# The warming matmuls behind the first projection, run over 64 rows each in alternate row tiles and banks

## The diff under test

The eight warming matmuls behind the first projection become fourteen. Each of them has 64 rows of the identity on both sides instead of 128, and the same 512 columns; even ones use rows 0 to 63 and bank 1, odd ones rows 64 to 127 and bank 5. All other warming matmuls stay as they were.

```diff
+ROW_TILE = 64
...
+def warm_row_tiles(chip, pe, banks, n):
+
+    for i in range(n):
+        rows = slice(ROW_TILE * (i % 2), ROW_TILE * (i % 2 + 1))
+        pe.matmul(chip.psum[banks[i % 2]][:, :], chip.identb[rows, :],
+                  chip.identb[rows, :].unsqueeze(1).to_broadcast([ROW_TILE, CHUNK // P, P]), start=True, stop=True)
...
-        FIRST_WARM, LOAD_WARM, COPY_WARM = 4, 8, 1
+        FIRST_WARM, LOAD_WARM, COPY_WARM = 4, 14, 1
...
             pe.matmul(c.psum[TAIL][:, 0:S], wk[:, :], c.ctxT[:, 0:S], start=True, stop=True).then_inc(k0_ready, 1)
-            keep_warm(c, pe, MAXB[1], LOAD_WARM)
+            warm_row_tiles(c, pe, (MAXB[1], PVB), LOAD_WARM)
             norm.tensor(pe, c.xn, 0, MAXB[0], norm.normed)
```

## The program it belongs to

```python
def _layernorm(x, axis=-1, eps=1e-05):
    m = jnp.mean(x, axis=axis, keepdims=True)
    v = jnp.var(x, axis=axis, keepdims=True)
    return (x - m) / jnp.sqrt(v + eps)

x = x + _L0_xattn_ref(_layernorm(x, axis=-1), ctx_1024, L0_xattn_Wq, L0_xattn_Wk, L0_xattn_Wv, L0_xattn_Wo, L0_xattn_bo)
x = x + _L0_ffn_ref(_layernorm(x, axis=-1), L0_ffn_wg, L0_ffn_w1, L0_ffn_w2, L0_ffn_w3, L0_ffn_sw1, L0_ffn_sw2, L0_ffn_sw3)
...
x = x + _L3_ffn_ref(_layernorm(x, axis=-1), L3_ffn_keys, L3_ffn_w1, L3_ffn_b1, L3_ffn_w2, L3_ffn_b2, L3_ffn_rw, L3_ffn_rb)
return x
```

## The kernel as it stood

| what | value |
|---|---|
| time, median of 2 runs | 389.26 us (388.85 to 389.66) |
| the profiled execution's own time | 387.79 us |
| its span, slowest core (core 7) | 386.1 us |
| spans of all cores | 381.5 to 386.1 us |
| mean granted TensorE clock, by core | 0.976 to 1.000 |
| TensorE matmuls busy | 357.0 us (92%) |
| VectorE, ScalarE, GpSimd busy | 253.1, 250.6, 155.4 us |

### Its profile

One profiled execution on the slowest core, in us unless ns is written; L12 is line 12 of the kernel. 1 busy time (PEld: TensorE's weight loads), 2 busy tenths in 40 slices (PEclk: granted clock), 3 DMA queues, 4 the chain that ended last, 5 costly groups with the idle time before them and its releaser, 6 DMA issues.

```text
span 386.1 us, 9120 instructions; the slowest of 8 cores (381.5 to 386.1 us)
## 1 busy us (share of the span) xinstructions
PE 357.0 (92%) x3243; PEld 268.6 (70%) x3243; DVE 253.1 (66%) x803; ACT 250.6 (65%) x588; POOL 155.4 (40%) x333
## 2 busy tenths in 40 slices
PE   5878999999999999899999998999988899999995
PEld 2556665666665655688897556997554569999995
DVE  5877778878788785559777864668768763313022
ACT  3686888888887885486756456314662678674560
POOL 7678667556443131649987821411022110000000
PEclk9999999999999999998989999999999999999998
DMA  4557647367365891240301992201400000000000
GB/s 118 125 154 188 172 118 209 88 200 208 79 204 133 252 298 51 50 87 3 82 3 66 286 341 48 82 2 65 155 2 2 2 3 2 0 2 8 1 2 8
DMA packets 39941, 37.60 MB, mean 97 GB/s; under 512 B 3749, under 2 KB 36952, under 8 KB 38872
## 3 DMA queue, kind: packets, MB, share of 16 engines
q1 hardware_dynamic: 39896, 37.01, 34.6%
HBM read 29.78 MB, written 7.21 MB: 96 GB/s over the span
## 4 chain that ended last, share of the span: by engine, by line
PE 62%; DVE 14%; ACT 9%; issue 5%; POOL 4%; DMA 3%; SPq 2%; POOLq 0%; DVEq 0%
PE bank L2303 12%; PE bank L2356 9%; PE bank L491 7%; PE bank L475 5%; PE bank L454 4%; PE bank L1350 3%; ACT a_probs L702 3%; ACT qs L670 3%; DVE h_nmax L1897 3%; PE bank L1994 3%; PE bank L1540 2%; PE bank L1966 2%; DMA ctxT<-in_ctxT 2%; PE bank L1883 2%; DVE qs L1217 1%
## 5 line engine op out<-in xcount | busy, mean ns | idle before, releaser
L769 DVE TENSOR_REDUCE a_nmax<-bank 128x2 f32<-128x512 f32 x128 | 82.3, 686 | 24.6 <-PE bank L454 24.1
L702 ACT ACTIVATE a_probs<-bank 128x512 f32<-128x512 f32 x128 | 70.9, 608 | 15.1 <-PE bank L475 14.4
L2303 PE MATMUL bank<-xnT,expert_weights 128*128 128x128 f32 x384 | 49.7, 285 | 1.6 <-issue 1.6
L475 PE MATMUL bank<-qs,ks 128*128 128x256 bf16 x256 | 49.3, 274 | 1.7 <-ACT qs L670 1.7
L454 PE MATMUL bank<-ks,qs 96*128 96x256 bf16 x256 | 49.1, 273 | 1.6 <-DMA ks<-a_k_dram 1.1
L2303 PEld LDWEIGHTS bank<-xnT,expert_weights 128*128 128x128 f32 x384 | 46.9, 199 | 2.4 <-issue 2.0
L491 PE MATMUL bank<-a_probs,vaug 128*32 128x256 f32 x512 | 34.3, 385 | 1.8 <-ACT a_probs L702 1.7
L1897 DVE TENSOR_REDUCE h_nmax<-bank 128x2 f32<-128x512 f32 (+1 forms) x48 | 29.6, 640 | 8.9 <-PE bank L1883 6.1
L475 PEld LDWEIGHTS bank<-qs,ks 128*128 128x128 bf16 x256 | 21.1, 97 | 19.4 <-ACT a_probs L702 8.3
L1350 PE MATMUL bank<-xnT,expert_weights 128*128 128x256 f32 x132 | 33.0, 403 | 0.3 <-ACT ctxT L1382 0.3
L1977 ACT ACTIVATE own_probs<-bank 128x512 f32<-128x512 f32 (+1 forms) x48 | 25.3, 560 | 7.7 <-PE bank L1966 6.9
(11 more groups left out here) (348 smaller groups left out, 742.2 us busy)
## 6 DMA issues: line engine op xcount, KB each, us to landing
expert_weights<-in_f_weights SPq DMA_DIRECT2D x8, 1024.0 KB, 11.6
expert_weights<-in_f_weights SPq DMA_DIRECT2D x8, 792.0 KB, 7.0
ks<-a_k_dram SPq DMA_DIRECT2D x32, 96.0 KB, 3.3
expert_weights<-in_f_weights SPq DMA_DIRECT2D x4, 768.0 KB, 12.2
qs<-a_q_dram SPq DMA_DIRECT2D x14, 192.0 KB, 2.9
a_k_dram<-a_parts SPq DMA_DIRECT2D x8, 192.0 KB, 3.5
a_q_dram<-a_parts SPq DMA_DIRECT2D x7, 192.0 KB, 3.3
ks<-a_k_dram SPq DMA_DIRECT2D x6, 192.0 KB, 3.3
```

The costliest lines, as they stand in the source:

```text
L475: i = pe.matmul(bank[:, t * S:(t + 1) * S], k[:, t * P:(t + 1) * P], q, start=True, stop=True)
L702: act.activation(probs[:, h % (2 * QUARTER), :], c.psum[SCB[(H * b + h) % len(SCB)]][:, :], ACT.Exp, scale=SCALE).then_inc(exp_done, 1)
L769: dve.tensor_reduce(nmax[:, h // 8, :, h % 8], c.psum[MAXB[h % 2]][:, :].rearrange("p (t k) -> p t k", t=2), AXX, ALU.max, negate=True).th ...
L2303: i = pe.matmul(bank[:, b * P:(b + 1) * P], self.w[:, e, b, :], h.xnT, start=True, stop=True)
```

## Timing with the edit

The kernel needs nearly the same time, 0.38% more.

The changed kernel took 389.64 us (median of 43 runs, 387.12 us the lowest), beside 387.70 us for the kernel before (42 runs, 386.83 us the lowest). The ratio is 1.0038, 95% interval 1.0023 to 1.0053: slower by about 1.5 us. The table ahead of the change had 389.26 us from two runs only; with 40 more the kernel before is at 387.70 us, so the loss is read from the ratio. Ratios leave out the executions in which one die ran slower as a whole. The profiled execution of the change took 391.19 us, above the median, so its trace shows a loss larger than the usual one.

What follows compares the result with a forecast made beforehand. The prediction took VectorE, not TensorE, to bound the opening where the change acts. It added 0 us on the path to the kernel before, giving 389.3 us, range 388.1 to 390.9.

Steps and rivals of the forecast that it cites:

- VectorE bounds the opening: Opening: VectorE's split and two normalising operations, 1.06 us from 8.05, hold the first transposes until 9.15 us.
- the warming ends ahead of it: Warming behind the first projection: 14 halves end at 8.8 us in turn or near 7.3 paired, before 9.15 us.
- the halves run side by side: Warming matmuls: left open; if two row tiles run together, seven slots end near 7.3 us, otherwise 8.8 us.
- the change gains nothing: Projections at 10.16 and 12.23 us: already 0.67 us against 1.06 us cold, so no higher clock to gain, 0 us.
- The strongest way to the other side: Opening: half rows leave the clock low; transposes 2.1 us late, projections 0.8 us more, 392.2 us; no separate chance given.
- The clock did not fall in the gap: TensorE's 1.66 us idle stretch from 7.49 us: the clock stayed up through it, so 0 us on the path.
- Nothing later in the kernel changes: Everything behind the opening: claimed to stay as before, adding no time.

## Afterwards

### Why the prediction held in its range and missed its sum

**The main cause of the measured loss (ratio 1.0038, about 1.5 us) is the length of TensorE's instruction stream, not the warming.** Six more matmuls with their weight loads are 12 more instructions. The kernel before with 12 added instructions that do no work, and its warming unchanged, took 1.0052 times as long (interval 1.0033 to 1.0072). The added instructions move the DMA load of a block of 16 KB of instructions from 23.5 us or later to 20.5 to 22.5 us in some cores (once 23 us, in a core that ran late). There the last stores of the query parts are under way: the projected queries go out to DRAM and come back as stacks, the operands of the score matmuls, and the loads of the stacks wait for these stores. A store takes 3.4 to 4.5 us instead of 2.0 to 2.5. TensorE's wait for the stacks grows from 1.6 to 3.0 us (the slowest core of the changed kernel), the granted clock falls to 0.50 in it, and by 39 us the core is 2.8 us behind. Two of eight cores had such a store in each profile of the changed kernel, none in two profiles of the kernel before, and the slowest core sets the time. With the 12 idle instructions four cores had the block at 20.5 to 22 us and just these four a late store.

The Trainium skill, "Runtime: NRT & Kernel Launch", section "Instruction fetch mechanics", says that a sequencer refills its instructions in blocks of 16 KiB over a DMA queue of its own, and that the cost of a block is mostly hidden. The first half agrees with the trace (26 packets, 0.43 MB, 16.5 KB each). The second does not hold for this kernel: the longer wait of TensorE was for the stacks and not for instructions, but the block held a DMA engine for 0.9 to 2.5 us, and a store of data behind it took up to 2 us more.

Point by point:

- That VectorE bounds the opening, and that the warming ends ahead of it: right. The transposes started at 9.16 us as before. The prediction gave 7.3 us as the end for pairs side by side; the 14 halves ended at 7.3 us in the slowest core, and at 8.6 us in a core whose clock rose late.
- Whether the halves run side by side was left open, and made no difference to the path. They do: ten of their weight loads in 0.96 us, where five full ones were. The Trainium skill, "TensorEngine Tiling (Array Packing)", section "Key Properties", has tiles working in parallel and a drain of the array at a change of the tiling; the trace agrees with the first, and shows the first half-row load 0.65 us behind the load before it, where the next full one came 0.10 us behind; whether that is the drain was not separated.
- That the change gains nothing, as the clock was up at 10 us: right for the gain.
- The strongest way to the other side, that half the rows do not raise the clock and the transposes start 2.1 us late: it did not happen. Seven pairs at the low clock are 7 x 0.43 = 3.0 us; they took 1.85 to 2.81 us in seven cores and 3.17 us in one, the transposes were on time, and the query projection at 10.16 us took 0.67 us in all eight, the time of the high clock. In a second profile of the change it took 1.12 us in one core of eight, as the clock had just fallen.
- "The clock did not fall in the gap" (TensorE's idle time ahead of the transposes), and so 0 us: this step was read from one core of one execution. With the change it fell near 11 us in one core of eight and in three of eight in a second profile, and in none of 16 before. It is a second cause, and the smaller one as far as the runs tell. With 7 full matmuls, as much array time as 7 pairs, it fell in two cores and the kernel took 1.0009 (0.9991 to 1.0028); with 8 half-row matmuls, half the array time of 8 full ones and no added instructions, it fell in six cores and the kernel took 1.0019 (1.0002 to 1.0036). On the same chip the change took 1.0046 (1.0028 to 1.0063); these two intervals overlap, so how the loss divides is not measured closely.
- "Nothing later in the kernel changes": this is the step that failed. From 21 us on a store took 3.94 instead of 2.16 us, and one core was 2.8 us behind by 39 us. The six added matmuls were counted as time on the array, 0 us of it on the path, and not as length of a stream that is itself loaded by DMA.
- The forecast of 389.3 us is near the 389.64 us measured for a bad reason: it started from two runs at 389.26 us, while 42 runs of the kernel before had a median of 387.70 us.

Open: why the same block is loaded at 21 us in some cores and at 25 us in others of one execution; why the block takes 0.9 us of a DMA engine in one core and 2.5 us in another; what makes the clock fall near 30 us in cores without a late store (one of eight in each profile of the change); and where 16 half-row matmuls lost their time (1.0061). They add 16 instructions, yet in the one profiled execution, which was without the loss, the block came at 23 us or later and no store was late; the seven others had single slow cores, as the change has, so the late store is likely there but not shown. A version of the change that keeps its 14 matmuls and has the block elsewhere was not achieved: 72 added waits moved the block to 17 to 20.5 us, but delayed the first matmul by 2 us.

### What to carry to other kernels

Instructions added to one engine, even where it idles, lengthen a stream that comes in by DMA in blocks: in a kernel tuned to fractions of a per cent, look for the instruction queue in the DMA view around each transfer that the path waits for, before and after. A run that adds as many instructions without work separates this from what the instructions do. And read the granted clock of all cores and of more than one execution: a wait of 1.6 us with the clock kept says little about a wait of 3 us, and one core with the clock up says little about eight.

### What the runs showed of the hardware that was not expected

- One block of instructions, 16.5 KB in one packet, takes 0.91 us of one DMA engine in one core (5.7% of 16 engines in 1 us) and 2.5 us in another (15.7%). Stores under way at that time landed up to 2.1 us late (up to 4.5 us instead of 2.0 to 2.5). Behind the block of 0.91 us, 59 packets of the store ran from 23 to 24.7 us at 7.1% of 16 engines, about one engine's time, where without a block the store was through by 22.6 us.
- Matmuls over rows 0 to 63 and 64 to 127 in turn, into two banks, run in pairs: one pair each 0.43 us at the low clock, as one full matmul. Both halves in one bank were not tried.
- Waits on a semaphore already met cost time: 36 instructions of them moved TensorE's first matmul from 2.75 to 4.81 us, 12 of them only to 2.84 us, as TensorE waits until 2.75 us in any case.
